# First shift of the cubic-interaction kernel: selections, base copy and product in halves, GpSimd rests for the second block

## The edit

- `shift(0, -1)` and `shift(0, 0)` become two matmuls of 256 columns each, each half into a bank of its own (the second halves into the two banks that layer 1 sums in later); the base copy (ScalarE) and the first product (VectorE) go in halves too.
- GpSimd builds the selection of t = 0, then symmetrises the first weight chunk, then builds t = 2 and 3; VectorE builds t = 1; ScalarE copies the base between its two selection copies.
- The rests of the second block (two VectorE steps of 256 columns) become one GpSimd step of 512 columns, after all the weight chunks.
- The weight loads are cut 1, 1, 2, 3 chunks (before 1, 2, 2, 2).
- 33 warm-up matmuls ahead of the shifts in place of 40, and 3 behind them; three shifts ahead of layer 1 in place of five, with two shifts behind `layer1(0, 0)` and two behind `layer1(0, 6)`.

```diff
@@ -29,7 +29,7 @@
 REST_ROW = 64
 ROWS_HL = REST_ROW + F
 SEL = F + SPT * PT - 1
-W0_PARTS = [(0, 1), (1, 3), (3, 5), (5, 7)]
+W0_PARTS = [(0, 1), (1, 2), (2, 4), (4, 7)]
 
 
 TILE = 128
@@ -59,15 +59,18 @@
 V_OPS = [sum(PIECES[i][1] for _, i in V_STEPS[:k]) for k in range(len(V_STEPS) + 1)]
 RING = 3
 W2_LOADS = [(i, min(i + 2, NG)) for i in range(0, NG, 2)]
-WARM, WARM_COLS = 40, 128
+WARM, WARM_GAP, WARM_COLS = 33, 3, 128
 
 
 SHIFTED = [(0, t) for t in range(-1, PT)] + [(1, t) for t in range(-1, PT)]
 SHIFT_AT = {item: u for u, item in enumerate(SHIFTED)}
-AHEAD = 5
-SEL_PARTS = [(-1, 0), (0, 1), (1, 4)]
+AHEAD = 3
+TWO_SHIFTS = [(0, 0), (0, 6)]
+SEL_PARTS = [(-1, 0), (0, 1), (2, 4)]
+SEL_BY_DVE = (1, 2)
 SEL_BY_ACT = (4, PT)
-SYM_AFTER = [[], [], [0, 1, 2, 3]]
+SYM_AFTER = [[], [0], [1, 2, 3]]
+SPLIT = [(0, -1), (0, 0)]
 X_PARTS = [(0, SEL + N // 2), (SEL + N // 2, SEL + N)]
 X1L_AT = {(1, 1): 1}
 Y1_AT = {(2, 1): 1}
@@ -151,6 +154,8 @@
         rest_ready = sem("rest_ready")
         sel_ready = sem("sel_ready")
         sel_act_ready = sem("sel_act_ready")
+        sel_dve_ready = sem("sel_dve_ready")
+        half_full = sem("half_full")
         shift_full = sem("shift_full")
         base_ready = sem("base_ready")
         w0_loaded = [sem(f"w0_loaded{i}") for i in range(len(W0_PARTS))]
@@ -197,6 +202,9 @@
         def shift_bank(k, t):
             return shift_banks[SHIFT_AT[k, t] % len(shift_banks)]
 
+        def split_bank(t, half):
+            return (Sbank if t == 0 else l1bank) if half else shift_bank(0, t)
+
         def cols_of(k):
             return slice(k * BW, (k + 1) * BW)
 
@@ -243,16 +251,27 @@
             def shift(k, t):
 
                 u = SHIFT_AT[k, t]
+                if (k, t) in SPLIT:
+                    pe.wait_ge(sel_ready, 2 * (SPLIT.index((k, t)) + 1))
+                    for half in range(2):
+                        at = slice(half * HW, (half + 1) * HW)
+                        if t < 0:
+                            pe.wait_ge(rest_ready, half + 1)
+                        pe.matmul(split_bank(t, half)[0:ROWS, at], sel[:, t + 1, :], xhl[:, at],
+                                  start=True, stop=True).then_inc(shift_full if half else half_full, 1)
+                    return
                 if t < 0:
                     pe.wait_ge(rest_ready, (k + 1) * HEADS // NB)
                 if k == 0 and t in [a for a, _ in SEL_PARTS]:
                     pe.wait_ge(sel_ready, 2 * ([a for a, _ in SEL_PARTS].index(t) + 1))
+                if (k, t) == (0, SEL_BY_DVE[0]):
+                    pe.wait_ge(sel_dve_ready, 2)
                 if (k, t) == (0, SEL_BY_ACT[0]):
                     pe.wait_ge(sel_act_ready, 2)
                 if u >= len(shift_banks):
                     was = SHIFTED[u - len(shift_banks)]
                     if was[1] < 0:
-                        pe.wait_ge(base_ready, was[0] + 1)
+                        pe.wait_ge(base_ready, was[0] + 2)
                     else:
                         pe.wait_ge(z_ready, was[0] * PT + was[1] + 1)
                 r = rows_of(max(t, 0))
@@ -341,12 +360,14 @@
             keep_warm(vbank[0], WARM)
             for item in SHIFTED[:AHEAD]:
                 shift(*item)
+            keep_warm(vbank[2], WARM_GAP)
             todo = SHIFTED[AHEAD:]
             for k in range(NB):
                 for t in range(PT):
                     layer1(k, t)
-                    if todo:
-                        shift(*todo.pop(0))
+                    for _ in range(2 if (k, t) in TWO_SHIFTS else 1):
+                        if todo:
+                            shift(*todo.pop(0))
             for j, i in STEPS:
                 scores(j, i)
                 if (j, i) in SUM_AT:
@@ -368,6 +389,12 @@
             def head_x(part):
                 at = slice(part * HW, (part + 1) * HW)
                 act.activation(xhl[0:F, at], xrow[:, SEL + part * HW:SEL + (part + 1) * HW], ACT.Copy).then_inc(head_ready, 1)
+
+            def copy_half_base(half):
+
+                at = slice(half * HW, (half + 1) * HW)
+                act.wait_ge(shift_full if half else half_full, 1)
+                act.activation(base[:, at], split_bank(-1, half)[0:ROWS, at], ACT.Copy).then_inc(base_ready, 1)
 
             def copy_base(k):
                 act.wait_ge(shift_full, SHIFT_AT[k, -1] + 1)
@@ -422,8 +449,9 @@
             head_x(1)
             act.wait_ge(gap_ready, 2)
             act.activation(sel_out(0, *SEL_BY_ACT), sel_in(*SEL_BY_ACT), ACT.Copy).then_inc(sel_act_ready, 1)
+            copy_half_base(0)
+            copy_half_base(1)
             act.activation(sel_out(REST_ROW, *SEL_BY_ACT), sel_in(*SEL_BY_ACT), ACT.Copy).then_inc(sel_act_ready, 1)
-            copy_base(0)
             act.wait_ge(x_loaded[1], 16)
             head_x(2)
             head_x(3)
@@ -457,11 +485,23 @@
 
             def products(k, t):
                 r = rows_of(t)
-                if t == 0:
-                    dve.wait_ge(base_ready, k + 1)
+                if k and t == 0:
+                    dve.wait_ge(base_ready, 3)
                 dve.wait_ge(shift_full, SHIFT_AT[k, t] + 1)
                 dve.tensor_tensor(z[0:r, t, cols_of(k)], shift_bank(k, t)[0:r, :], base[0:r, cols_of(k)],
                                   ALU.mult).then_inc(z_ready, 1)
+
+            def half_product(half):
+
+                at = slice(half * HW, (half + 1) * HW)
+                dve.wait_ge(base_ready, half + 1)
+                if half:
+                    dve.wait_ge(shift_full, SHIFT_AT[0, 0] + 1)
+                else:
+                    dve.wait_ge(half_full, 2)
+                op = dve.tensor_tensor(z[0:ROWS, 0, at], split_bank(0, half)[0:ROWS, at], base[0:ROWS, at], ALU.mult)
+                if half:
+                    op.then_inc(z_ready, 1)
 
             def rest_x1(k):
                 dve.wait_ge(x1h_ready, k + 1)
@@ -526,12 +566,14 @@
             dve.wait_ge(x_loaded[0], 16)
             rest_x(0)
             rest_x(1)
-            products(0, 0)
-            products(0, 1)
-            dve.wait_ge(x_loaded[1], 16)
-            rest_x(2)
-            rest_x(3)
-            for t in range(2, PT):
+            dve.wait_ge(gap_ready, 2)
+            dve.tensor_copy(sel_out(0, *SEL_BY_DVE), sel_in(*SEL_BY_DVE)).then_inc(sel_dve_ready, 1)
+            dve.tensor_copy(sel_out(REST_ROW, *SEL_BY_DVE), sel_in(*SEL_BY_DVE)).then_inc(sel_dve_ready, 1)
+            half_product(0)
+            half_product(1)
+            for t in range(1, 5):
+                products(0, t)
+            for t in range(5, PT):
                 products(0, t)
             for t in range(4):
                 products(1, t)
@@ -608,6 +650,12 @@
                     pool.wait_ge(sel_ready, 2 * part + 2)
                     for k in SYM_AFTER[part]:
                         symmetrise(k)
+            pool.wait_ge(w0sym_ready, len(W0_PARTS))
+            pool.wait_ge(x_loaded[1], 16)
+            pool.wait_ge(head_ready, HEADS)
+            pool.tensor_tensor(xhl[REST_ROW:ROWS_HL, BW:N], xrow[:, SEL + BW:SEL + N], xhl[0:F, BW:N].bitcast(F32),
+                               ALU.subtract).then_inc(rest_ready, HEADS // NB)
+            pool.wait_ge(rest_ready, HEADS)
             for i in range(NG):
                 rest_w1(i)
             for j in range(TILES):
```

## The computation

```python
# x0 = r_inputs (512, 39, 16); f0 (39*39, 128), f1, f2 (128*39, 128)
xk = x0
outs = []
for W in (f0, f1, f2):
    b, f, d = x0.shape
    g = xk.shape[1]
    z = einsum('bfd,bgd->bfgd', x0, xk).reshape(b, f * g, d)
    cur = einsum('bpd,pm->bmd', z, W)
    outs.append(cur)
    xk = cur
return sum(concatenate(outs, axis=1), axis=-1)     # (512, 384)
```

## The kernel as it stood

| | before |
|---|---|
| time, median of 3 runs | 90.67 us (90.59 to 91.1) |
| the profiled execution's own time | 90.54 us |
| its span, slowest core (all cores: 87.7 to 88.8) | 88.8 us |
| granted TensorE clock, mean of each core | 1.000 |
| TensorE matmul busy | 85.0 us, 96% of the span |
| VectorE / GpSimd / ScalarE busy | 67.2 (76%) / 63.5 (72%) / 51.6 us (58%) |
| TensorE's share of the chain that ended last | 91% |

### One profiled run, no edit

The page is one execution under the profiler, slowest core; times in us unless marked ns, Lnnn a source line. Parts: engine busy times, 40 slices in busy tenths (PEclk is TensorE's granted clock), DMA queues, the critical chain, the costliest instruction groups (busy, mean ns, idle before and its releaser), DMA issues.

```text
span 88.8 us, 1640 instructions; the slowest of 8 cores (87.7 to 88.8 us)
## 1 busy us (share of the span) xinstructions
PE 85.0 (96%) x498; PEld 64.6 (73%) x498; DVE 67.2 (76%) x216; ACT 51.6 (58%) x161; POOL 63.5 (72%) x72
## 2 busy tenths in 40 slices
PE   5999999999999999999999999999999999999980
PEld 5965355544788887887888888788788888878660
DVE  4429956775097997999798698699699868899521
ACT  3662569700688478288378658837828847921310
POOL 1288699999228988958867878886985896897000
PEclk9999999999999999999999999999999999999999
DMA  1989999999993000000000000000000000000010
GB/s 29 175 215 253 324 319 317 329 344 312 353 361 136 0 4 0 0 0 15 0 0 0 11 0 0 0 0 0 4 0 0 0 0 0 0 4 7 0 29 8
DMA packets 3521, 7.88 MB, mean 89 GB/s; under 512 B 682, under 2 KB 1130, under 8 KB 3384
## 3 DMA queue, kind: packets, MB, share of 16 engines
q1 hardware_dynamic: 3460, 7.69, 28.4%
q10 hardware_dynamic: 52, 0.08, 0.2%
HBM read 7.67 MB, written 0.10 MB: 88 GB/s over the span
## 4 chain that ended last, share of the span: by engine, by line
PE 91%; DVE 4%; ACT 2%; issue 1%; POOL 0%; DVEq 0%; POOLq 0%
PE vbank L298 9%; PE vbank L299 9%; PE vbank L300 9%; PE sbank L296 8%; PE sbank L295 8%; PE sbank L294 7%; PE Sbank L268 7%; PE l1bank L268 5%; PE vbank L322 5%; PE Sbank L316 3%; PE vbank L296 3%; PE vbank L295 3%; PE vbank L294 3%; PE l1bank L335 3%; PE vbank L335 2%; PE vbank L259 2%
## 5 line engine op out<-in xcount | busy, mean ns | idle before, releaser
L511 DVE SCALAR_TENSOR_TENSOR acc<-vbank,xcol,acc 128x128 f32<-128x128 f32 x168 | 46.0, 343 | 6.4 <-PE vbank L300 6.0
L410 ACT ACTIVATE prod<-sbank,xcol 128x128 f32<-128x128 f32 x128 | 36.4, 370 | 16.6 <-PE sbank L296 16.4
L575 POOL TENSOR_TENSOR prod<-prod,prod 128x512 f32<-128x512 f32 x24 | 31.1, 1294 | 6.9 <-ACT prod L410 3.9
L298 PE MATMUL vbank<-w1h,x1l 128*128 128x512 f32 (+1 forms) x37 | 15.6, 420 | 0.0
L299 PE MATMUL vbank<-w1h,x1h 128*128 128x512 f32 (+1 forms) x37 | 14.1, 380 | 0.0
L300 PE MATMUL vbank<-w1l,x1h 128*128 128x512 f32 (+1 forms) x37 | 14.1, 380 | 0.0
L565 POOL TENSOR_TENSOR w1l<-w1raw,w1h 128x512 fp32r<-128x512 f32 (+1 forms) x10 | 12.1, 1259 | 0.7 <-ACT w1h L366 0.7
L294 PE MATMUL sbank<-w1h,x1h 128*128 128x512 f32 x29 | 11.7, 404 | 0.0
L296 PE MATMUL sbank<-w1h,x1l 128*128 128x512 f32 x29 | 11.4, 393 | 0.0
L295 PE MATMUL sbank<-w1l,x1h 128*128 128x512 f32 x29 | 11.4, 392 | 0.0
L588 POOL TENSOR_TENSOR prod<-prod,acc 128x256 f32<-128x256 f32 x7 | 5.2, 738 | 4.7 <-DVE acc L511 4.7
(11 more groups left out here) (66 smaller groups left out, 110.3 us busy)
## 6 DMA issues: line engine op xcount, KB each, us to landing
w1raw<-w SPq DMA_DIRECT2D x9, 256.0 KB, 7.7
w2raw<-w SPq DMA_DIRECT2D x4, 512.0 KB, 13.7
xd<-xdiag SPq DMA_DIRECT2D x1, 1280.0 KB, 11.8
w0pair<-w SPq DMA_DIRECT2D x3, 256.0 KB, 5.8
w2raw<-w SPq DMA_DIRECT2D x1, 448.0 KB, 15.9
w1raw<-w SPq DMA_DIRECT2D x1, 192.0 KB, 8.5
xcol<-xcols SPq DMA_DIRECT2D x1, 156.0 KB, 8.9
w0pair<-w SPq DMA_DIRECT2D x1, 128.0 KB, 2.7
```

What stands on the lines that cost most here:

```text
L298: pe.matmul(out, l, wh, start=True, stop=False)
L410: op = act.activation(out[:, e * M:(e + 1) * M], sbank[k % RING][:, e * M:(e + 1) * M], ACT.Copy, scale=xcol[:, j * F + f + e:j * F + f + ...
L511: op = dve.scalar_tensor_tensor(a, src, x, a, ALU.mult, ALU.add)
L575: pool.tensor_tensor(p[:, :], o[:, :], p[:, :], ALU.add).then_inc(adds_done[j], 1)
```

## Measured

The kernel now needs 0.95% more time.

| | before | after |
|---|---|---|
| time, median | 90.73 us (90.59 to 91.1, 5 runs) | 91.7 us (91.68 to 91.77, 5 runs) |
| ratio | | 1.0095, 95% interval 1.0065 to 1.0124 |
| the profiled execution's own time | 90.54 us | 91.7 us |
| its span, slowest core | 88.8 us | 89.9 us |
| first scores matmul: slowest core / the others | 22.14 / 21.03 to 22.01 us | 23.28 / 21.31 to 21.78 us |

What follows compares the result with a forecast made beforehand. Latencies up to the first product, then TensorE, were taken as the bound. 0.7 + 0.77 - 0.46 = 1.0 us, taken as 0.8 for fixed costs and GpSimd's tight series: 90.67 - 0.8 = 89.9 us, range 89.3 to 91.2.

Steps and rivals of the forecast that it cites:

- What bounds the kernel: From layer 1's start: a chain of latencies up to the first product, then TensorE up to the scores and beyond.
- The start of layer 1, 0.7 us sooner: At the head: 33 warm-ups free TensorE at about 4.7 us; with halves, layer 1 starts 0.7 us sooner.
- The gap of 0.77 us that would go: Between products 1 and 2: weight loads idle 0.77 us during VectorE's second-block rests; moving these to GpSimd removes it.
- Two shifts moved from ahead of layer 1 to inside it, -0.46 us: Inside layer 1: two shifts of 0.23 us that ran ahead of it now cost 0.46 us in all.
- GpSimd's rests in time: Second block: GpSimd should finish the rests at about 11.5 us, before TensorE asks for them at about 12.
- The clock as the way to slower, at 91.5 us: Early matmuls: full speed 3 to 4 us later, layer 1 loses 1.7 us; slower by over 0.5% had chance 0.18.

## Afterwards

### Why the prediction was wrong

The forecast was 89.9 us, 0.8 us faster; the kernel takes 91.7 us, about 1 us slower. The main cause is that TensorE's clock rises too late on some cores, because seven warm-up matmuls were taken away. With 40 warm-ups again and all else as changed the kernel took 90.33 us (ratio 0.9932); the kernel before with 33 took 92.39 us (against 90.82 us with 40), with cores at 1.2 GHz beyond 11 us. The step of the prediction that failed is that its sum took the shorter warm-up as a gain alone and had no term for the clock.

- **What bounds the kernel**, the latency up to the first product and then TensorE through to the end: right. The lag of the late core at the first scores matmul, 1.90 us (23.28 against 21.38 us), comes out as 1.9 us of span (89.9 against 88.0 us).
- **The start of layer 1, 0.7 us sooner**: about right, but not on every core. It came 0.42 to 0.89 us sooner on seven cores (core 0: 7.46 to 6.63 us) and 0.21 us later on core 3, which had been the first. On core 2, the late one, it came 0.55 us sooner.
- **The gap of 0.77 us that would go**, while VectorE computed the second block's rests: mis-sized. That was idle time of the weight loads, part of which matmuls under way covered. Between matmul starts the third `layer1` pair came 1.38 us after the second on core 2 before, against a steady 1.09: 0.3 us. Core 0 had 0.17 us, and the six others none. With the rests put back on VectorE, at 40 warm-ups, the kernel took 90.54 us, 0.21 us more. Core 2 of the kernel before, the second and the third pair:

```profile
8.64 1.02 PE L268 MATMUL l1bank<-z,w0sym 117*128 117x512 f32 x2
...
10.02 1.12 PE L268 MATMUL l1bank<-z,w0sym 117*128 117x512 f32 x2
```

- **Two shifts moved from ahead of layer 1 to inside it, -0.46 us**: right. Core 1, which had no gap, starts layer 1 0.77 us sooner (7.40 to 6.63 us) and the scores 0.30 us sooner (21.68 to 21.38 us): 0.77 - 0.46 = 0.31 us. Even with no late core the slowest core would have gained 0.4 us (88.8 to 88.4), not 0.8. The two kernels without late cores bear this out: they gained 0.49 us (40 warm-ups) and 0.56 us (36) on the 90.82 us of the kernel before beside them.
- **GpSimd's rests in time**: right. They ended at 11.2 us on core 1, and the shift that needs them ran at 11.8.
- **The clock as the way to slower, at 91.5 us**: this was named only as the strongest risk, and all slower outcomes together got a chance of 0.18. Its effect was nearly of the right size: core 2 had full speed at about 10.3 us, where it had it at 6.9 us before, and lagged by 1.9 us, where 1.7 us was expected. It was put down to fewer warm-ups together with the pauses between the half shifts; the fewer warm-ups suffice, as the kernel before with 33, which has no half shifts, rose late too. The weight was too low because the time is that of the slowest of eight cores: by their spans a late rise struck 10 of 40 core executions but 5 of 5 executions of the kernel. The trace of before also held the warning: its cores reach full speed at moments spread from about 3.9 us (core 3, where the last ten warm-ups follow each other by 0.06 us) to 7 us (core 6, in the fourth shift), and the last of them has it just before layer 1 starts. The forecast looked at one core. TensorE's timeline of the kernel before, core 3 and then core 6:

```profile
4.08 0.72 PE L322 MATMUL vbank<-zeros 128*128 128x128 bf16 x10
```

```profile
6.28 0.78 PE L259 MATMUL vbank<-xhl,sel 103*117 103x512 f32 x1
6.85 0.47 PE L259 MATMUL sbank<-xhl,sel 103*117 103x512 f32 x1
7.16 0.40 PE L259 MATMUL vbank<-xhl,sel 103*117 103x512 f32 x1
```

The Trainium skill, "TensorE: Matmul & The Clock Gate", section "What's actually happening", says that "the default state is throttled, and activity releases the throttle". The traces agree: on core 2 before, the 40 warm-ups took 4.45 us, 0.11 us for 128 columns, which is the lower level of 1.2 GHz, and with seven warm-ups fewer the rise on core 2 came only at about 10.3 us. The same section says that the moment of the transition varies, by 500 ns either way. It varied here too, but by more: over 3 us from core to core of one execution.

What stays open: how much the pauses between the half shifts add, and the two shifts that no longer run ahead of layer 1. The kernel before with 33 warm-ups has no halves and five shifts ahead, and rose late too, so neither is needed for the loss; filling the pauses while 33 warm-ups stay was not tried. Nor do 40 warm-ups rule a late core out: of the 25 further executions of the kernel before, one took 91.87 us, with one core span of 90.1 us at a granted clock of 1.00. It was not traced, so that this is a late rise is not shown.

### What to carry to other kernels

In this kernel the warm-up had to keep TensorE at work until the clock of the last core had risen, so judge a cut in it from the early matmuls of every core, not of one. The metric takes the slowest of eight: if each core is late with a chance of one in four, independently of the others, nine executions in ten have a late one (an estimate, 1 - 0.75^8 = 0.90), and here all five had. Ending the warm-up when the first operand lands gained 0.55 us of start on core 2, which then fell 1.9 us behind core 0, as its clock stayed low; with three of the seven put back the kernel took 90.26 us, as good as with all seven (90.33 us). And take a gap from the starts of matmuls, not from the idle time of weight loads.

### What the runs showed of the hardware

- The granted clock in the profile's rows was 1.00 over a stretch in which 512 columns took 0.43 us (6.9 to 9.9 us of core 2, five matmul records), as over the next 3 us, most of which ran at 0.23 us for 512 columns (nine records). The half-speed level at the start of a kernel was visible only in the matmuls' own times.
- The lateness came in steps: a core span of the changed kernel lay either at 87.8 to 88.8 us or at 89.8 to 90.0 us, with nothing between, in 40 core executions. The kernel before with 33 warm-ups had three groups in 32: 88.0 to 89.0, 89.6 to 90.1 and 91.1 to 91.4 us. In its traced execution the core of 89.6 us had full speed from about 9.6 us and those of 91.1 to 91.4 us from 12.7 to 13.0 us (worked out from the matmul starts).
- GpSimd's 39x512 subtraction took 1.09 us, VectorE's two of 39x256 together 0.84 us at 4.16 us and 1.29 us at 7.95 us of the kernel before. Why the same two steps took longer later was not tested.
